# Later sends of routed rows, and other places for three groups of TensorE work, in a two-layer transformer kernel

### What is the reference?

```python
# layer 0: softmax attention, then experts that choose tokens
g, m = jax.lax.top_k(probs.transpose(0, 2, 1), k)      # k = 128 tokens for each expert
xin = x[batch_idx, m]
h = gelu(einsum('nekd,edf->nekf', xin, w1)); h = einsum('nekf,efd->nekd', h, w2)
out = zeros.at[batch_idx, m].add(g[..., None] * h)
...
# layer 1: linear attention
q, k = elu(q) + 1, elu(k) + 1
context = einsum('bthd,bthe->bhde', k, v)
out = einsum('bthd,bhde->bthe', q, context) * z
...
# layer 1: tokens that choose two experts
topk_w, topk_idx = jax.lax.top_k(probs, 2)
out = 0.5 * gelu(flat @ shared_W + shared_b)
for e in range(8):
    out = out + combine[:, e:e+1] * (gelu(flat @ W1[e] + b1[e]) @ W2[e] + b2[e])
```

### Which lines change?

On GpSimd the second pair of sends waits for the copy of the next sequence's first four groups of picked rows, where there is a next sequence; the third and fourth pair wait for the seventh and eighth expert's output, where they waited for the sixth and seventh. On TensorE the second transposition of picked rows goes from place 30 to 27 (its copy on ScalarE from 31 to 28), the latents from 11 to 12 and the values from 15 to 16. Within a place the experts' work comes first.

```diff
                 if it.route:
                     for n in range(NT):
-                        if n:
-                            work[21 + 2 * n].append(lambda n=n: pace((5, 5, 6, 7)[n]))
+                        if n == 1 and it.ffn_next:
+                            work[23].append(lambda: pool.wait_ge(xin_ready, 2 * nn + 3))
+                        elif n:
+                            work[21 + 2 * n].append(lambda n=n: pace((5, 6, 7, 8)[n]))
                         work[21 + 2 * n].append(lambda n=n: send_rows(n))
...
                         work[29].append(lambda: gelu0(nn + 1, 0))
-                        work[31].append(lambda: gathered(nn + 1, 1))
+                        work[28].append(lambda: gathered(nn + 1, 1))
...
                     if it.ffn_next:
                         work[22].append(lambda: picked_T(nn + 1, 0))
-                        work[30].append(lambda: picked_T(nn + 1, 1))
+                        work[27].append(lambda: picked_T(nn + 1, 1))
...
-                    for q, f in ((9, norm1_T), (11, latents), (12, queries), (14, keys), (15, values), (19, contexts),
+                    for q, f in ((9, norm1_T), (12, latents), (12, queries), (14, keys), (16, values), (19, contexts),
                                  (22, attend), (24, att_T), (26, project_o)):
```

### What did one profiled run look like?

One profiled execution on the slowest core, in us unless ns is written; L12 is line 12 of the kernel. 1 busy time (PEld: TensorE's weight loads), 2 busy tenths in 40 slices (PEclk: granted clock), 3 DMA queues, 4 the chain that ended last, 5 costly groups with the idle time before them and its releaser, 6 DMA issues.

```text
span 1156.1 us, 21723 instructions
## 1 busy us (share of the span) xinstructions
PE 983.9 (85%) x6352; PEld 627.7 (54%) x6352; DVE 765.0 (66%) x1940; ACT 591.4 (51%) x1257; POOL 452.3 (39%) x631
## 2 busy tenths in 40 slices
PE   4599999999899999995089898999997987896992
PEld 3122333333243433332088788888887887896770
DVE  3668787878787878887168855655656555554552
ACT  1047676767666767773024434524533654564551
POOL 3030313132232323121324456655654437455673
PEclk9569999999999999997589998999999989998996
DMA  4533333333242424330700001001000112123332
GB/s 133 151 120 84 121 93 121 94 118 96 95 119 89 124 87 127 130 115 10 279 21 20 15 24 31 22 25 32 23 19 27 48 36 60 44 58 106 106 91 73
DMA packets 57728, 92.15 MB, mean 80 GB/s; under 512 B 9658, under 2 KB 41576, under 8 KB 56982
## 3 DMA queue, kind: packets, MB, share of 16 engines
q1 hardware_dynamic: 46806, 59.09, 18.1%
q0 software_dynamic: 10816, 31.84, 7.8%
HBM read 50.02 MB, written 41.29 MB: 79 GB/s over the span
## 4 chain that ended last, share of the span: by engine, by line
PE 34%; DVE 5%; issue 4%; ACT 3%; DMA 2%; POOL 2%; DVEq 0%; ACTq 0%; POOLq 0%; SPq 0%
PE a L2156 6%; PE a L2167 5%; PE tb L1980 5%; PE a L1972 5%; PE a L1990 4%; PE c L1946 2%; PE b_ L1946 2%; DMA xg<-tokens_dram,row_of 1%; PE b_ L2042 1%; ACT weights L1553 1%; PE b_ L1941 1%; PE tb L2148 1%; ACT L1504 1%; PE b_ L2034 1%; DMA back_dram<-weights,target 1%
## 5 line engine op out<-in xcount | busy, mean ns | idle before, releaser
L634 DVE TENSOR_REDUCE nmax<-ps_s 128x1 f32<-128x512 f32 x512 | 324.6, 683 | 83.9 <-PE ps_s L799 82.8
L528 ACT ACTIVATE p_ring<-ps_t 128x512 f32<-128x512 f32 x512 | 287.1, 597 | 138.2 <-PE ps_t L810 132.3
L821 PE MATMUL ps_av<-p_ring,v_ext 128*32 128x512 f32 x1024 | 137.9, 612 | 0.0
L1313 POOL DMA_INDIRECT back_dram<-weights,target x78 | 87.6, 1123 | 91.3 <-DVE weights L1890 75.2
L799 PE MATMUL ps_s<-weights 72*128 72x512 bf16 x256 | 107.2, 423 | 18.4 <-DMA weights<-q_parts_dram 15.0
L1553 ACT ACTIVATE weights<-a,wtile 128x128 f32<-128x128 f32 x312 | 89.4, 372 | 62.5 <-PE a L2156 61.5
L2156 PE MATMUL a<-hTt,wtile 128*128 128x128 f32 x624 | 90.5, 292 | 20.0 <-issue 15.1
L810 PE MATMUL ps_t<-weights 75*128 75x512 bf16 x256 | 101.0, 395 | 2.9 <-ACT p_ring L528 1.8
L810 PE MATMUL ps_t<-q_stack,k_stack 75*128 75x512 bf16 x256 | 96.7, 382 | 3.9 <-ACT p_ring L528 2.0
L799 PE MATMUL ps_s<-k_stack,q_stack 72*128 72x512 bf16 x256 | 98.1, 383 | 1.3 <-DVE nmax L634 1.3
L2156 PEld LDWEIGHTS a<-hTt,wtile 128*128 128x128 f32 x624 | 83.2, 207 | 24.9 <-issue 21.0
(11 more groups left out here) (280 smaller groups left out, 1631.1 us busy)
## 6 DMA issues: line engine op xcount, KB each, us to landing
rows_dram<-wmod POOLq DMA_DIRECT2D x8, 2340.0 KB, 8.8
q_parts_dram<-q_parts SPq DMA_DIRECT2D x40, 128.0 KB, 2.3
xt<-rows_dram SPq DMA_DIRECT2D x78, 65.0 KB, 1.8
weights<-k_parts_dram SPq DMA_DIRECT2D x16, 288.0 KB
weights<-q_parts_dram SPq DMA_DIRECT2D x16, 288.0 KB
k_stack<-k_parts_dram SPq DMA_DIRECT2D x16, 288.0 KB
q_stack<-q_parts_dram SPq DMA_DIRECT2D x16, 288.0 KB
wall<-in_wall SPq DMA_DIRECT2D x1, 4112.0 KB, 20.2
```

Source lines behind the costliest of these rows:

```text
L528: nc.scalar.activation(probs[:, u % RING, :], ps_t[u % TBANKS][:], ACT.Exp, scale=HD ** -0.5).then_inc(exp_done, 1)
L634: nc.vector.tensor_reduce(nmax[:, js, n:n + 1], ps_s[u % SBANKS][:], AX.X, ALU.max, negate=True).then_inc(max_done, 1)
L821: last = nc.tensor.matmul(ps_av[32 * g:32 * (g + 1), :], v_ext[par][:, t, HG * j + g, :], probs[:, (HG * k + g) % RING, :], start=(t == 0) ...
L1313: nc.gpsimd.indirect_dma_start(out=scratch["back"].ap(), out_offset=bass.IndirectOffsetOnAxis(ap=target[j % YT][:, 0:1], axis=0), in_=yt[j ...
```

### What were the times without the change?

| what | before |
|---|---|
| median of the runs, us | 1157.41 |
| profiled execution: its time / its span, us | 1157.8 / 1156.1 |
| TensorE busy | 983.9 us, 85% |
| VectorE busy | 765.0 us, 66% |
| ScalarE busy | 591.4 us, 51% |
| GpSimd busy | 452.3 us, 39% |
| DMA | 92.15 MB, mean 80 GB/s |

### What was predicted before the run?

TensorE was taken to set the pace of an iteration, with small waits. 17 us of delay in six iterations less about 4.5 us of remaining gain made +12.5 us, so 1170 us, between 1160 and 1181.

### Faster or slower?

Slower: a run takes 1.2% more time than it did.

The kernel after took 1172.01 us (median of ten runs, 1169.03 to 1174.46), the kernel before 1158.23 us beside it; the ratio is 1.0121 with a 95% interval of 1.0102 to 1.0141. The change made the kernel slower by about 14 us.

What follows compares the result with a forecast made beforehand.

Steps and rivals of the forecast that it cites:

- The later pair delays rs_f by at least 3.4 us: GpSimd: the last pair of sends, ahead of the next normalisation, begins at least 3.4 us later and moves rs_f as much.
- TensorE reaches the transposition of hrow, the normalised rows, 2.8 us later in each iteration: TensorE: late hrow, with a slack of only 0.6 us before, makes it stand at the transposition, 2.8 us per iteration.
- A sixth iteration, stage 5, costs 2.8 us as well: TensorE: the 2.8 us delay at hrow's transposition was counted in six iterations, stages 0 to 5.
- The moves in TensorE's order would gain 9 to 10 us alone, of which 4.5 us are left beside the late sends: TensorE: shorter waits for q_exp and copied rows give 9 to 10 us; 0.9 us in five iterations stays, about 4.5.
- The time named for sends that cost nothing, about 1143 us: Strongest other side: TensorE late to the transposition anyway, both gains kept, slow clock gone; about 1143 us; chance of faster 0.08.
- The slow clock is neutral, one wait shorter and one longer: TensorE: clock of 0.66 behind the q_exp wait may be saved, the new wait may lose the same; set against each other.
- 17 of delay: TensorE: 2.8 us later at hrow's transposition in each of six iterations, 17 us.
- the lost second gain: TensorE: removing the second expert's wait for copied rows, 5.0 us in five iterations, vanishes in the wait at hrow's transposition.

### Why was the prediction right?

The main cause is the place of the fourth pair of sends in GpSimd's order. The change lets it wait for the eighth expert's output, and GpSimd's part of the next normalisation stands behind it in the same queue, though its input is ready 4.0 us earlier. With that pair alone moved behind the first step of the normalisation (rs_f), and every new wait kept, the kernel took 1146.83 us, 0.8% less than the kernel before beside it (1156.31 us). The change itself took 1172.01 us, 1.2% more than the kernel before beside it (1158.23 us).

Point by point:

- *The later pair delays rs_f by at least 3.4 us.* Right: measured from the attention's output projection, rs_f moved from 3.47 to 7.28 us in the iteration that was read, 3.8 us.
- *TensorE reaches the transposition of hrow, the normalised rows, 2.8 us later in each iteration.* Right in mechanism and a little small: over five iterations the distance from the projection to that transposition grew by 2.8, 3.3, 4.3, 3.3 and 2.9 us, 3.3 us on the mean. The wait did not show up mainly at hrow, as the prediction named it, but one step earlier: VectorE's xh_f, the step of the normalisation between rs_f and hrow, waited 4.6 us for rs_f in each iteration, the next expert's output y stood behind xh_f on VectorE, and TensorE waited 16.6 us in five iterations for that y and only 2.5 us for hrow. It is the same chain, but for 2.27 us of VectorE in one iteration that the profile does not explain.
- *A sixth iteration, stage 5, costs 2.8 us as well.* Near in size, but its way to the end was not shown. The transposition moved there too, by 4.3 us. From the last of the five projections to the first load of routed rows it took 8.9 us more: those loads need every row of the first six sequences, the last of these sends was through 8.9 us later, and the load queue waited 7.2 us for them, where it waited 2.2. Behind that load 6.2 us came back, for a reason that stays open, so 2.7 us are left. That this meets 2.8 may be luck.
- *The moves in TensorE's order would gain 9 to 10 us alone, of which 4.5 us are left beside the late sends.* The first was too small: alone they took the kernel to 1143.28 us, 13.0 us faster than before. (The time named for sends that cost nothing, about 1143 us, counted the clock as well, and met it.) The second was about right: the change is 0.4% below the late sends alone (ratios 1.0121 and 1.0161), about 4.6 us, though those two intervals touch and the figure is uncertain. So the gain did not go missing by a fault in the moves; the new wait took most of it, since TensorE only arrived earlier at a place where it had to stand.
- *The slow clock is neutral, one wait shorter and one longer.* Not quite. Over the five iterations the same matmuls kept TensorE busy 189.99 us before, 187.05 us with the moves alone, and 193.25 us with the change, at mean granted clocks of 0.95, 0.97 and 0.93. Busy time multiplied by clock is nearly one value (180, 181 and 180 us), so the differences are the clock's: the shorter waits saved 2.9 us by it, and the late sends, on top of the moves, cost 6.2 us.

Over the five iterations the terms make 14 us of delay less 4.5 us of gain, 9.5 us, and 10.1 us was measured. The sum, 12.5 us, came close to the measured 14 in part by luck, because gains and costs were both put too small: against the moves alone (ratios 1.0121 and 0.9901) the late sends cost 2.2%, about 25 us, where the prediction's terms make about 22, namely 17 of delay and the 5 of the lost second gain.

### What carries over to other kernels?

When a transfer is made to wait longer on an engine that also computes, look at what stands behind it in that engine's queue: the transfer's own lateness may cost little, and the next computation, ready long ago, is what becomes late. Here, moving the waiting transfer behind the first step of that computation kept the wait and gave back nearly all of the loss. A gain that lets an engine arrive earlier at a semaphore is worth no more than the slack of whoever signals it: the moves in TensorE's order gave 13.0 us alone and about 4.6 us beside the late sends. So two changes made together should be added along the chain and not as separate sums.

### What did the runs show of the hardware?

TensorE's clock amplified what the waits did. In the stretch behind TensorE's wait of 2.98 us for y in the kernel after, with the wait of 1.15 us for hrow in it, the granted clock was 0.72 on the mean (0.99 from 738 to 740 us, 0.50 and 0.66 in the next two stretches of 2 us, 1.00 from 744):

```profile
738.00:744.00 6.00, 4.75 (x29) 4.60 (x29) 3.94 (x14) 0.59 (x1) 4.51 (x5) 0.72 0.00 0
```

In the kernel before, the clock was 0.66 from 750 to 755 us, behind a wait of 1.36 us for q_exp. With the moves alone, where that wait was 0.50 us, the stretch around it stayed at full clock:

```profile
742.00:747.00 5.00, 3.73 (x32) 3.22 (x31) 4.32 (x9) 4.44 (x7) 3.16 (x3) 1.00 0.05 13
```

Of the extra 17.9 us that the late sends cost in five iterations on top of the moves (219.21 - 201.29), 6.2 us is busy time of the same matmuls at a lower clock. The Trainium skill, "TensorE: Matmul & The Clock Gate", Part 1, says that the clock has two levels, half and full. The trace agrees: in the kernel after, the eight matmuls of an expert's output take 1.06 us from start to end where the granted clock is 1.00 (820 to 823 us), and 2.05 us where it is 0.50 (826 to 829 us), behind a wait:

```profile
826.27 2.05 PE L1982 MATMUL tb<-weights,hid 128*128 128x128 f32 x8 [2.98 <-DVE y L1657]
```

Also, the length of a send in GpSimd's row is not the transfer: it takes 0.97 us there, and the median from issue to landing is 2.3 us in the kernel after. The Trainium skill, "Perfetto Trace Analysis", section "DMA Instruction — SWDGE (GPSIMD)", says that the profiler's end of such an instruction is the end of generating descriptors. The trace agrees in that the landing comes well behind the end of the row, at 2.3 us against 0.97 us; what GpSimd does within the row no run shows.
